# Attention biases in the table rows, and two norms worked out tile by tile in two halves

## The diff under test

Four things. (1) The attention biases are added by VectorE where it takes the product out of PSUM, so the rows of the table carry them; ScalarE's copy of the product is gone in n1 and n4b, and so are the later bias passes. (2) In n2 ScalarE takes relu(acc x 1/den), GpSimd adds that to X, and VectorE follows four tiles behind with the statistics; the norm is worked out for tiles 0 to 13 and for 14 to 25; ScalarE writes the rows straight into H, not halved; half of w_a (2:4) is scaled by 0.5 instead. (3) TensorE's transposes read H, and VectorE copies them to HT and adds the rows to X in pairs, behind the second norm; the loads of gate values into H wait for both. (4) In n5 GpSimd multiplies the own rows, VectorE adds, divides and takes statistics tile by tile, and the norm comes in the same two halves.

```diff
+HALVES = ((0, 14), (14, NT))
+X_LAG = 4
...
-            store_rows(n2, "xrow", table_gate, H, D)
+            store_rows(n2, "h", table_gate, H, D)
...
             sp.wait_ge(*n2.at("stored", 16 * PAIRS))
+            sp.wait_ge(*n2.at("tr", 4 * PAIRS))
+            sp.wait_ge(*n2.at("xrow", PAIRS))
...
# GpSimd, n2
-            with pool.Fori(0, NT) as t:
-                pool.wait_ge(*n2.at("own", t + 1))
-                pool.tensor_tensor(H[:, bass.ds(t, 1), 0:D], H[:, bass.ds(t, 1), 0:D], b_gat[:, :].unsqueeze(1),
-                                   ALU.add).then_inc(n2("own_biased"), 1)
-            pool.wait_ge(*n2.at("var", 1))
+            for t in range(NT):
+                pool.wait_ge(*n2.at("relu", t + 1))
+                pool.tensor_tensor(X[:, t, :], X[:, t, :], acc[:, t, 0:D], ALU.add).then_inc(n2("x"), 1)
+            pool.wait_ge(*n2.at("x", NT))
             pool.memset(acc[:, :, 0:D], 0.0).then_inc(acc_cleared, 1)
...
# GpSimd, n5
+            pool.wait_ge(*n5.at("shares", 1))
+            for t in range(NT):
+                own = H[:, t, 0:D].rearrange("p (h c) -> p h c", h=HEADS)
+                pool.tensor_tensor(own, own, w_self[:, t, :].unsqueeze(2).broadcast_to([P, HEADS, D // HEADS]),
+                                   ALU.mult).then_inc(n5("own"), 1)
             times_gamma(n5, acc, gam_heads)
...
# ScalarE
-            product_rows(n1, ACT.Relu, D + 1, False)
+            product_rows(n1, ACT.Relu, D + 1, False, copied=False)
...
+            split = HALVES[0][1]
+            for t in range(NT):
+                gat_relu(t)
+                if t + 1 == split + X_LAG:
+                    part_sqrt(act, n2, 0, *HALVES[0])
+                for u in range(2 * (t - split - X_LAG), 2 * (t - split - X_LAG) + 2):
+                    if 0 <= u < split:
+                        gate_row(u, 0)
+            part_sqrt(act, n2, 1, *HALVES[1])
+            for t in range(split, NT):
+                gate_row(t, 1)
...
-            product_rows(n4b, ACT.Copy, TW, True)
+            product_rows(n4b, ACT.Copy, TW, True, copied=False)
...
# VectorE
             def score_columns(ph, heads, t, k):
-                dve.wait_ge(*ph.at("row", t + 1))
+                dve.wait_ge(*ph.at("mm", 2 * t + 2))
+                nc.vector.tensor_tensor(H[:, bass.ds(t, 1), 0:D + heads], banks[4 + k][:, 0:D + heads].unsqueeze(1),
+                                        (b_gat if heads == 1 else b_heads)[:, :].unsqueeze(1), ALU.add).then_inc(ph("row"), 1)
...
+            for t in range(NT + X_LAG):
+                if t < NT:
+                    nc.vector.scalar_tensor_tensor(out=acc[:, t, 0:D], in0=H[:, t, 0:D], scalar=w_self[:, t, 0:1],
+                                                   in1=acc[:, t, 0:D], op0=ALU.mult, op1=ALU.add).then_inc(n2("received"), 1)
+                u = t - X_LAG
+                if u >= 0:
+                    stats_of(n2, X[:, u, :], "x", u)
+                for part, (lo, hi) in enumerate(HALVES):
+                    if u == hi:
+                        part_rstd(seq, n2, part, lo, hi)
+                    if u + 1 == hi:
+                        dve.wait_ge(*n2.at("part_stats", hi))
+                        part_var(seq, n2, lo, hi)
+            part_rstd(seq, n2, 1, *HALVES[1])
+            for it in range(PAIRS):
+                pair = slice(2 * it, 2 * it + 2)
+                dve.wait_ge(*n2.at("h", 2 * it + 2))
+                nc.vector.tensor_tensor(X[:, pair, :], X[:, pair, :], H[:, pair, 0:D], ALU.add).then_inc(n2("xrow"), 1)
+                dve.wait_ge(*n2.at("tr", 4 * it + 4))
+                nc.vector.tensor_copy(HT[:, pair, :, :].rearrange("p t b n -> p (t b n)"),
+                                      banks[it % 4]).then_inc(n2("ht"), 1)
...
-            attention_end(HEADS)
-            seq.done(nc.vector.tensor_tensor(acc[:, :, 0:D], acc[:, :, 0:D], on_tiles(b_heads), ALU.add))
-            norm_stats(seq, acc, n5)
+            attention_shares(HEADS, n5)
+            for t in range(NT + 2):
+                if t < NT:
+                    gathered(n5, t, HEADS)
+                if 1 <= t < NT + 1:
+                    received(n5, t - 1, HEADS)
+                u = t - 2
+                if u >= 0:
+                    stats_of(n5, acc[:, u, 0:D], "received", u)
...
+            part_rstd(seq, n5, 1, *HALVES[1])
             dve.wait_ge(bias_added, 3 * NT)
-            scaled_add(n5, acc, False)
+            for t in range(NT):
+                dve.wait_ge(*n5.at("gamma", t + 1))
+                nc.vector.tensor_tensor(X[:, t, :], X[:, t, :], acc[:, t, 0:D], ALU.add).then_inc(n5("xrow"), 1)
```

More of the change, by code:

```diff
@@ L136, in gnn_four_layers @@
         b_gcn = sb("b_gcn", [P, D])
-        b_gat = sb("b_gat", [P, D])
+        b_gat = sb("b_gat", [P, D + 1])
         b_msg = sb("b_msg", [P, D])
-        b_heads = sb("b_heads", [P, D])
+        b_heads = sb("b_heads", [P, TW])
         b_add = sb("b_add", [P, D])
@@ L320, in gnn_four_layers @@
         n2 = Phase("n2", n1, pair_wise | {"agg": NT, "nd": NT})
-        n3 = Phase("n3", n2, norm | {"h": NT, "tr": 4 * PAIRS, "ht": NT, "xrow": NT, "stored": 16 * PAIRS})
+        n3 = Phase("n3", n2, {"var": 2, "std": 2, "rstd": 2, "shares": 1, "received": NT, "part_stats": NT, "h": NT, "tr": 4 * PAIRS, "ht": PAIRS, "xrow": PAIRS, "stored": 16 * PAIRS})
         n3b = Phase("n3b", n3, {"agg": PAIRS, "tr": 4 * PAIRS, "ht": PAIRS, "mm": 4 * PAIRS, "out": NT, "w_in": 32})
@@ L391, in norm_scales, with part_var, part_rstd, part_sqrt @@
                                            op0=ALU.mult, op1=ALU.mult).then_inc(ph("rstd"), 1)
+        def part_var(seq, ph, lo, hi):
+            t = slice(lo, hi)
+            seq.start(nc.vector.tensor_tensor(mean2[:, t], stats[:, t, 1], stats[:, t, 4], ALU.add))
+            seq.start(nc.vector.tensor_tensor(gap[:, t], stats[:, t, 1], stats[:, t, 4], ALU.subtract))
+            seq.done(nc.vector.tensor_tensor(var[:, t], stats[:, t, 2], stats[:, t, 5], ALU.add))
+            seq.done(nc.vector.scalar_tensor_tensor(out=gap[:, t], in0=gap[:, t], scalar=0.25, in1=gap[:, t],
+                                                    op0=ALU.mult, op1=ALU.mult))
+            seq.done(nc.vector.scalar_tensor_tensor(out=var[:, t], in0=var[:, t], scalar=1.0 / D, in1=gap[:, t],
+                                                    op0=ALU.mult, op1=ALU.add))
+            nc.vector.tensor_scalar(var[:, t], var[:, t], EPS, None, ALU.add).then_inc(ph("var"), 1)
+        def part_rstd(seq, ph, part, lo, hi):
+            t = slice(lo, hi)
+            seq.engine.wait_ge(*ph.at("std", part + 1))
+            seq.done(nc.vector.reciprocal(rstd[:, t], nmr[:, t]))
+            nc.vector.scalar_tensor_tensor(out=nmr[:, t], in0=mean2[:, t], scalar=-0.5, in1=rstd[:, t],
+                                           op0=ALU.mult, op1=ALU.mult).then_inc(ph("rstd"), 1)
+        def part_sqrt(act, ph, part, lo, hi):
+            act.wait_ge(*ph.at("var", part + 1))
+            nc.scalar.activation(nmr[:, lo:hi], var[:, lo:hi], ACT.Sqrt).then_inc(ph("std"), 1)
         def norm_sqrt(act, ph):
@@ L435, in _ @@
                          (gam_msg, m_gamma), (gam_heads, a_gamma)):
-                sp.dma_start(t[:, :], everywhere(v)).then_inc(rest, 16)
+                sp.dma_start(t[:, 0:D], everywhere(v)).then_inc(rest, 16)
             sp.dma_start(row_upd[:, :], m_bu.rearrange("(o d) -> o d", o=1)).then_inc(rest, 16)
@@ L625, in _ @@
             pool.memset(ones[:, :], 1.0).then_inc(consts, 1)
+            pool.memset(b_gat[:, D:D + 1], 0.0).then_inc(consts, 1)
+            pool.memset(b_heads[:, D:TW], 0.0).then_inc(consts, 1)
             seq.done(pool.memset(ident[:, :], 0.0))
@@ L674, in _ @@
             gather_rounds(g1, table_gat, D + 1, ROUND, G_b)
-            with pool.Fori(0, NT) as t:
-                pool.wait_ge(*n2.at("own", t + 1))
-                pool.tensor_tensor(H[:, bass.ds(t, 1), 0:D], H[:, bass.ds(t, 1), 0:D], b_gat[:, :].unsqueeze(1),
-                                   ALU.add).then_inc(n2("own_biased"), 1)
-            pool.wait_ge(*n2.at("var", 1))
+            for t in range(NT):
+                pool.wait_ge(*n2.at("relu", t + 1))
+                pool.tensor_tensor(X[:, t, :], X[:, t, :], acc[:, t, 0:D], ALU.add).then_inc(n2("x"), 1)
+            pool.wait_ge(*n2.at("x", NT))
             pool.memset(acc[:, :, 0:D], 0.0).then_inc(acc_cleared, 1)
             pool.wait_ge(*g1.at("mm", STEPS))
-            pool.wait_ge(*n2.at("xrow", NT))
             pool.wait_ge(*n2.at("stored", 16 * PAIRS))
@@ L726, in norm_row, with product_rows @@
                                      bias=nmr[:, bass.ds(t, 1)], scale=rstd[:, bass.ds(t, 1)]).then_inc(ph("h"), 1)
-            def product_rows(ph, func, width, own_rows, also=None, to=H):
+            def product_rows(ph, func, width, own_rows, also=None, to=H, copied=True):
                 if own_rows:
@@ L739, in tile @@
                         norm_row(ph, t + 2, k, True)
```

(87 more changed lines are left out.)

## What the kernel has to compute

```python
h = relu(layernorm(x));  x = x + relu(gat_conv(relu(gcn_conv(h))))   # one head, bias b2
h = relu(layernorm(x));  x = x + gated_conv(h, edge_attr)            # sigmoid gate per edge
h = relu(layernorm(x));  x = x + message_layer(h)
h = relu(layernorm(x));  x = x + attention(h)                        # eight heads, bias, then a norm with gamma, beta

def gat_conv(...):            # the same in attention, by heads
    xw = x @ W
    e = leaky_relu((xw @ a_src)[src] + (xw @ a_dst)[dst], 0.2)
    ex = exp(e - segment_max(e, dst)[dst])
    alpha = ex / (segment_sum(ex, dst)[dst] + 1e-16)
    return segment_sum(alpha * xw[src], dst) + b
```

## The kernel as it stood

| | before |
|---|---|
| median of 3 runs | 3510.5 us |
| profiled execution, own time | 3511.7 us |
| its span in the trace | 3509.9 us |
| granted TensorE clock, mean | 0.862 |
| VectorE busy | 2363.3 us (67%) |
| GpSimd busy | 2170.6 us (62%) |
| TensorE matmul busy | 2575.1 us (73%) |
| ScalarE busy | 1251.8 us (36%) |

### Its profile

How to read it: one execution, slowest core, us unless ns; L and a number is a source line. 1 busy time by engine, 2 the same in 40 slices (tenths; PEclk the granted TensorE clock), 3 DMA queues, 4 the chain that set the end, 5 groups by cost and what they waited for, 6 DMA issues and landing times. The chain is left out here.

```text
span 3509.9 us, 58726 instructions
## 1 busy us (share of the span) xinstructions
PE 2575.1 (73%) x11066; PEld 1797.0 (51%) x11067; DVE 2363.3 (67%) x6714; ACT 1251.8 (36%) x2780; POOL 2170.6 (62%) x2205
## 2 busy tenths in 40 slices
PE   4779999955766663788888788888889636666661
PEld 3456666633444441466665555666666424444440
DVE  8766666535666667566667335777774438888888
ACT  2122222223333333666666233333333533333331
POOL 0077777727777773577777305777772367777772
PEclk9789999986777776899999899999999867777775
DMA  3155555534444450788888403333332044444441
GB/s 88 44 153 173 172 172 169 161 92 121 126 125 125 127 122 12 229 266 264 261 260 257 88 21 93 104 104 102 102 103 39 22 119 127 127 126 127 127 84 37
DMA packets 235551, 453.74 MB, mean 129 GB/s; under 512 B 49949, under 2 KB 149685, under 8 KB 235446
## 3 DMA queue, kind: packets, MB, share of 16 engines
q0 software_dynamic: 99840, 274.68, 29.7%
q1 hardware_dynamic: 135606, 178.02, 15.1%
HBM read 380.24 MB, written 72.28 MB: 129 GB/s over the span
## 5 line engine op out<-in xcount | busy, mean ns | idle before, releaser
L1533 DVE TENSOR_TENSOR acc<-acc,psum 128x256 f32 (+2 forms) x2080 | 876.1, 421 | 399.6 <-PE psum L1064 243.8
L1064 PE MATMUL psum<-G,onehot 128*128 128x256 f32 x2496 | 781.8, 409 | 158.2 <-DVE acc L1533 139.7
L1064 PEld LDWEIGHTS psum<-G,onehot 128*128 128x128 f32 x2496 | 429.2, 192 | 398.6 <-DVE acc L1533 281.9
L654 POOL DMA_INDIRECT G<-table_gcn,srcI x416 | 394.7, 949 | 304.2 <-DVEq L1489 174.6
L654 POOL DMA_INDIRECT G<-table_msg,srcI x416 | 396.0, 952 | 207.9 <-issue 90.5
L654 POOL DMA_INDIRECT G<-table_gate,srcI x416 | 405.8, 975 | 159.8 <-issue 84.5
L1218 PE MATMUL psum<-G,onehot 128*128 128x258 f32 (+1 forms) x576 | 224.6, 543 | 4.2 <-DVE G L1723 1.5
L1096 PE MATMUL psum<-w_gate,HT 128*128 128x256 f32 x832 | 218.8, 386 | 0.0
L1879 DVE SCALAR_TENSOR_TENSOR G<-H,G 128x256 f32<-128x256 f32 x416 | 175.5, 422 | 55.7 <-DMA G<-table_gate,srcI 35.5
L654 POOL DMA_INDIRECT G<-table_heads,srcI x144 | 148.6, 1032 | 92.4 <-DMA table_heads<-H 48.8
L1314 PE MATMUL psum<-Q,H 128*128 x832 | 200.6, 385 | 3.2 <-DVE G L1942 3.2
(11 more groups left out here) (292 smaller groups left out, 4992.9 us busy)
## 6 DMA issues: line engine op xcount, KB each, us to landing
H<-gate_rows SPq DMA_DIRECT2D x416, 128.0 KB
gate_rows<-HT SPq DMA_DIRECT2D x52, 512.0 KB
HT<-dloc_rows SPq DMA_DIRECT2D x52, 512.0 KB, 4.3
gate_rows<-Q SPq DMA_DIRECT2D x46, 512.0 KB
HT<-in_edge_attr SPq DMA_DIRECT2D x52, 128.0 KB
G<-table_gcn,srcI POOLq DMA_INDIRECT x416
G<-table_gate,srcI POOLq DMA_INDIRECT x416
G<-table_msg,srcI POOLq DMA_INDIRECT x416
```

What stands on the lines that cost most here:

```text
L654: pool.indirect_dma_start(out=places[b][:, k, 0:width], out_offset=None, in_=table, in_offset=bass.IndirectOffsetOnAxis(ap=srcI[:, step:st ...
L1064: nc.tensor.matmul(banks[4 + k % 2][:, 0:D], onehot[:, k, :], G[:, k, 0:D], start=True, stop=True).then_inc(ph("mm"), 1)
L1533: nc.vector.tensor_tensor(acc[:, bass.ds(reg, 1), 0:width], acc[:, bass.ds(reg, 1), 0:width], banks[sums_in[k % len(sums_in)]][:, 0:width] ...
```

## Measured

The kernel needs nearly the same time, 0.35% less.

The changed kernel takes 3495.1 us (median of 6, 3494.7 to 3500.1) against 3510.3 us (median of 6): ratio 0.9965, 95% interval 0.9955 to 0.9976. It is 15 us faster. The profiled execution has a span of 3492.3 us against 3509.9, 17.6 us less.

What follows compares the result with a forecast made beforehand. Where the change acts, serial node stages between edge loops were taken as the bound, not TensorE. Gains of 16 us (one-head norm), 4 us (product stages) and 3 us (end) summed to 23 us, so 3487 us, range 3474 to 3500.

Steps and rivals of the forecast that it cites:

- the one-head norm: Stage behind the one-head attention: 14 row tiles written while later tiles are summed; 16 us of gain, not 25.
- the product stages: Both product loops: ScalarE loses a 0.387 us copy per tile, VectorE takes it with the bias; 4 us gain together.
- the end: Last stage: four passes of 7.1 us become one GpSimd pass beside two VectorE passes; 2 to 3 us gain.
- The strongest way to the other side: GpSimd holds VectorE at the end, product stages slow, gating loop swallows the earlier start: 3520 us; slower had chance 0.02.
- the wait for the gate loads: One-head norm: gate loads into H wait for VectorE's 13 pairs, about 1.35 us each, until near 1409 us.
- ScalarE becomes the pace: One-head norm: ScalarE writes 14 rows of 0.6 us beside the ReLUs, so all sums end near 1386 us.
- its 4 us for GpSimd's memset: Behind the one-head norm: the memset of acc may hold VectorE for some 4 us, as it did before.
- a chain over three engines: Product stages: both loops ran at about 1.5 us a tile, in a chain over three engines.
- the price of the disturbed passes: End: GpSimd's pass takes 22 us; beside it VectorE takes about 1.7 us a tile for twelve tiles, 1.06 after.
- its own last add near 3503: End of the changed kernel: last add near 3503 us against 3503.4 before, after the second half is normed near 3487.

## Afterwards

### Why the prediction was right in range and direction, and wrong in its terms

The kernel was forecast at 3487 us (3474 to 3500), 23 us faster, and came to 3495.1 us, 15 us faster. The direction and the range held. The sum did not: it had 16, 4 and 3 us for the one-head norm, the product stages and the end, where the traces have 27.8, 4.4 and 6.4, that is 38.6 in all against 23. A loss of 15.7 us in the eight-head edge loop, which it did not have, took back what these terms missed, and the one-head edge loop took 4.8 us more. That the total came near is luck. With that loss taken out the change is worth 30.5 us (3478.5 us against 3509.0), still inside the range.

**Main cause of the outcome.** The gain is the shorter stage behind the one-head attention, 72.7 to 44.9 us, and the shorter end, 71.2 to 64.8 us. Against them stands the eight-head edge loop, 613.2 to 628.9 us, and that loss comes from where its code lies in VectorE's program. It is shown from both sides: with 47 idle instructions ahead of the loop the kernel before took 3528.5 us instead of 3509.0, with the same 6 pauses of up to 3.5 us at the jump back; with 209 ahead of it the changed kernel took 3478.5 us instead of 3495.1, without them. With 30 they stayed, at 3497.2 us. Over all runs the loop took 628.9 to 630.6 us in five traces with the pauses and 611.3 to 613.2 in three without. The Trainium skill ("Runtime: NRT & Kernel Launch", section "Instruction fetch mechanics") has the rule that fits: two blocks of 256 instructions are held, and a jump out of them waits for a transfer. The traces agree: the instruction queue moved 28 packets more with the pauses than without (115 against 87, 0.94 against 0.71 MB), and two smaller pauses inside the loop's body of 367 instructions stand 254 instructions apart by count, the later one 29 earlier when 30 idle instructions are put ahead. One thing does not fit: when the one-head loop was moved by 110 instructions its own traffic stayed as it was (41 and 42 packets), where it was expected to go.

**The step that failed: a stage whose code is not changed keeps its time.** The forecast added up the stages that the diff touches and took the edge loops as they were. The eight-head one, whose VectorE code the change leaves alone, took 15.7 us more, from 613.2 to 628.9. The strongest way to the other side that it named, disturbed passes at the end, longer product stages and a gain swallowed by the gating loop, did not happen either: the end gained, no product stage grew by more than 0.1 us, and the last gather of the gating loop still started 24.2 us earlier.

**One-head norm, forecast 16 us, measured 27.8: the wait for the gate loads was mis-sized.** The forecast's own path gave a first gather about 25 us earlier, and then cut this to 16, because the loads of gate values into H also wait for VectorE's pairs. The gather started 27.3 us earlier. The loads were indeed slower to come, 20.4 us earlier, because a pair took 1.2 us against 1.35 forecast but began at 1389.3 us. But the first gated product came 22.9 us earlier and the next stage's first copy 25.1. In the kernel before, the first products waited 15.0 us for gathered rows and not for the loads; now they wait 8.2 us in all for the loads. So the late loads took the place of a wait that was there before, and of the 27.3 us only 2.2 are missing at the next stage's first copy; the first store of the eight-head table came 27.1 us earlier. The failed step is the 9 us that the forecast took off for the loads.

**What carried the stage.** Not the halves. With the norm in one part the stage took 46.6 us against 44.9, and 72.7 before. With one part, the sums and statistics took 24.6 us where they had taken 39.6 in the kernel before, and the rest of the stage 22.0 where it had taken 33.1. The first part fits sums at 0.87 us a tile, where the old loop needed 1.73 us beside GpSimd and 1.06 alone; the second fits rows written straight to H at 0.5 us each, where a pair cost 1.86 us. The two were not taken back one by one. The forecast that ScalarE becomes the pace while it writes rows held (1.39 us a tile), and so did its 4 us for GpSimd's memset, which holds up a small VectorE instruction: with the memset held back the stage took 40.6 us instead of 44.9.

**Product stages, forecast 4 us, measured 4.5 and -0.1, and little kept.** One-head: VectorE's add takes 0.43 us in place of ScalarE's copy of 0.39 and of the hop to VectorE that followed it, and the stores span 31.1 us instead of 35.6. The edge loop behind it then took 4.8 us longer in this pair of traces. Over all runs it took 587.8 to 592.8 us in six traces of the changed kernel and its variants and 587.6 and 588.0 in two of the kernel before, so the loss is between nothing and 5 us, no more sharply known than that. What sets the end of that loop was not found. Eight-head: TensorE is busy 33.8 us of 37 in both kernels at a granted clock of 1.00, which is 2.4 GHz, and the stage took 35.4 and 35.5 us with ScalarE's copy and without it. The forecast called that loop a chain over three engines; that TensorE sets its pace instead fits these numbers, but no run tested it.

**End, forecast 3 us, measured 6.4: the price of the disturbed passes was too high.** GpSimd's own pass took 19.1 us for 26 tiles, where 22 were forecast, and beside it VectorE took 1.51 us a tile, not 1.7; so the first half was normed 26.6 us behind the loop and not 29.3, and the second 43.7 and not 48.3. The 1.7 was right for what followed: six tiles beside GpSimd's gamma pass took 1.73 us each. The Trainium skill ("SBUF — State Buffer", section "Who interferes with whom") names a cause: VectorE's second read goes through a port pair shared with GpSimd, and whoever comes second waits for the other's instruction. The trace agrees: beside GpSimd two VectorE passes with two SBUF operands took 0.49 and 0.83 us against 0.40 and 0.41 alone, while the statistics with one operand stay at 0.41.

The forecast also read the kernel before wrongly here. It took the last add to end at 3503.4 us, which is two adds too early; the chain goes on to

```profile
3504.36 0.94 DVE X L1982
```

and so to 3505.3 us. Against 3503.4 its own last add near 3503 was a gain of 0.4 us, not of 2 to 3. Measured from the loop's end, the last add now ends 7.8 us earlier (58.8 us behind it against 66.6), of which 6.4 are left in the span, because the last store is issued 1.2 us behind that add and no longer at once.

### What to carry to other kernels

Read every stage after a change, not only those in the diff: unrolling code ahead of a loop can move the loop's code, and a pause of "issue" at the first instruction of a loop body, once per jump back, with more packets on the instruction queue, is its sign. A few idle instructions placed where the engine waits anyway test it, and here won 16.7 us. Before splitting a norm into halves, price what the early rows take from the engine that feeds the sums: here the split was worth 1.7 us of 27.8.

### What the runs showed that was not expected

- A jump back in a VectorE loop body of 367 instructions brought no pause or one of 3.2 to 3.5 us, by its place alone; 6 jumps made 15.7 to 17.4 us of loop time, 0.5% of the kernel.
- The instruction queue also moves 41 packets in the one-head edge loop, against 14 in the eight-head one without pauses, and this traffic did not go when the one-head loop was moved by 110 instructions (42 packets; 87 in all with and without). Its cause is open, and no "issue" pause shows at that loop's jump, where VectorE waits 110 us in all for TensorE.
- Two smaller pauses of the same kind, 0.17 and 0.46 us, stood inside that body, 254 instructions apart by count, and the later one came 29 instructions earlier when 30 were put ahead of the loop: such pauses show where the code is cut into blocks.
- A TensorScalar on 12 elements a partition waited 4.4 us for a GpSimd memset to end, while five small instructions with two inputs or a scalar just before it, beside the same memset, took 0.17 to 0.18 us each.
